# Attention score stacks of float32r parts made on the chip, in place of bfloat16 parts passed through DRAM

## The edit

The parts are two instead of three, each float32r. A query stack holds the parts (high, high, low) and a key stack (high, low, high), so that one product of 58 rows gives what main and rest gave. VectorE masks off the high part, GpSimd (for the first chunk of tokens VectorE) subtracts it for the low one, and GpSimd copies the high one. TensorE then multiplies the parts with 0/1 selection matrices (`spread`), which puts them on the rows of the stack in PSUM, together with the ALiBi rows from small tables, and ScalarE copies the bank into the stack (`place`). The tables are set up by VectorE and GpSimd at the start. The queries of the projection are read from the keys' x with a step of 2, and x is so ordered on the host that this fits both cores of a batch. The negated maximum goes in two float32 parts. The orders of the engines are strings in the file, one letter per task, in place of the scheduler. Of the strings only the start of TensorE's is shown.

```diff
-PARTS = 3
...
-Q_MAIN, K_MAIN = (0, 0, 1), (1, 0, 0)
-Q_REST, K_REST = (0, 1, 2), (2, 1, 0)
...
+PARTS = 2
+K_PARTS, Q_PARTS = (0, 1, 0), (0, 0, 1)
+assert set(zip(Q_PARTS, K_PARTS)) == {(i, j) for i in range(PARTS) for j in range(PARTS) if i + j < PARTS}
+PRODUCT_ROWS = len(K_PARTS) * D
+ALIBI_ROWS, MAX_ROWS = PARTS * NCH, PARTS
+FIXED_ROWS = ALIBI_ROWS + MAX_ROWS
+STRIP_ROWS, SCORE_ROWS = PRODUCT_ROWS + ALIBI_ROWS, PRODUCT_ROWS + FIXED_ROWS
+assert SCORE_ROWS <= HALF
+HIGH_BITS = 0xFFFFF000
...
-FULL_BUFFERS, BUFFERS = 3, 4
+FULL_BUFFERS, HIGH_BUFFERS, BUFFERS = 2, 2, 3
+SPREADS = [step for c in range(NCH) for step in (("k", c, 0, 0), ("q", c, 0), ("k", c, 0, 1), ("k", c, 1, 0), ("q", c, 1), ("k", c, 1, 1))]
...
+def needed_spreads(c, g):
+    return [x for x, step in enumerate(SPREADS) if (step[0] == "q" and step[1:] == (c, stack_half(g))) or (step[0] == "k" and step[1] <= c and step[2:] == (stack_half(g), g % PLACED_PAIRS))]
...
-def plan(later_ns=LATER, told=None):
...
-ORDER, RING_ITEMS, PLANNED_NS = plan()
...
+IN_ORDER = {
+    "pe": ("kqkwwkqpppssppssksTsppppptwpscspcsvswswswtscsskscsqtscstvvsscpcsvskppcsvvscpcpsvvspotcssvcswscvoocsvvscvvoscvYsctssvscyc"
...
+ORDER = {engine: order_of(engine) for engine in IN_ORDER}
...
-    scr_q = nc.dram_tensor("q_parts", (KC, STORED, D, H // KC // 2, 2, TQ), BF16, kind="Internal").ap()
-    scr_k = nc.dram_tensor("k_parts", (KC, STORED, D, H // KC // 2, 2, T), BF16, kind="Internal").ap()
...
-        rest = {e: m.sb(f"rest_{e}", [P, CH]) for e in ("dve", "pool")}
-        parts = m.sb("parts", [P, BUFFERS, STORED, CH], BF16)
-        k_stack = m.sb("k_stack", [P, 2, H // 2, T], BF16)
-        q_stack = m.sb("q_stack", [P, 2, NCH, H // 2, CW], BF16)
+        high = m.sb("high", [P, HIGH_BUFFERS, CH])
+        parts = m.sb("parts", [P, BUFFERS, PARTS, CH], F32R)
+        spread_by = m.sb("spread_by", [P, len(KINDS), KC, 2, HALF], F32R)
+        k_table = m.sb("k_table", [P, NCH, P], F32R)
+        q_table = m.sb("q_table", [P, KC, 2, P], F32R)
+        offset = m.sb("key_offset", [P, CH], F32R)
+        chunk = m.sb("chunk_rows", [P, NCH], F32R)
+        k_stack = m.sb("k_stack", [P, H // 2, T], F32R)
+        q_stack = m.sb("q_stack", [P, NCH, H // 2, CW], F32R)
...
+        def high_parts(eng, name):
             w = split_place(name)
...
             eng.wait_ge(ring_free[SLOT[name]], FREE[name])
...
+            if w >= HIGH_BUFFERS:
+                wait_low(eng, SPLITS[w - HIGH_BUFFERS])
+                wait_copied(eng, SPLITS[w - HIGH_BUFFERS])
+            eng.tensor_scalar(high[:, w % HIGH_BUFFERS].bitcast(U32), full[:, w % FULL_BUFFERS].bitcast(U32), HIGH_BITS, None, ALU.bitwise_and).then_inc(high_done, 1)
+        def low_parts(eng, key, name):
+            w = split_place(name)
+            parts_free(eng, w)
+            eng.wait_ge(high_done, HIGHS.index(name) + 1)
+            eng.tensor_tensor(parts[:, w % BUFFERS, 1], full[:, w % FULL_BUFFERS], high[:, w % HIGH_BUFFERS], ALU.subtract).then_inc(low_done[key], 1)
+        def copy_parts(eng, name):
+            w = split_place(name)
+            parts_free(eng, w)
+            eng.wait_ge(high_done, HIGHS.index(name) + 1)
+            eng.tensor_copy(parts[:, w % BUFFERS, 0], high[:, w % HIGH_BUFFERS]).then_inc(copy_done, 1)
...
-            def store_parts(name):
-                w = split_place(name)
-                u, c = w % BUFFERS, name[1]
-                sp.wait_ge(split_done[u], w // BUFFERS + 1)
-                if name[0] == "k":
-                    dst = scr_k[name[2]].rearrange("s d h e t -> (d h e) s t")[:, :, c * CH:(c + 1) * CH]
-                    sp.dma_start(dst, parts[:, u]).then_inc(parts_stored[u], 16)
...
-            def load_stack(split, stack, src, main_at, rest_at, sem):
-                w = split_place(split)
-                sp.wait_ge(parts_stored[w % BUFFERS], 16 * stores_up_to(w))
-                for e in range(2):
-                    rows = src[:, :, :, e].rearrange("s d h t -> (s d) h t")
-                    row = product_row(e)
-                    for half, at in ((MAIN_HALF, main_at), (REST_HALF, rest_at)):
-                        sp.dma_start(stack[row:row + PARTS * D, half], rows[at * D:(at + PARTS) * D]).then_inc(sem, 16)
-            def load_keys(c, o):
-                heads, tokens = half_heads(o), slice(c * CH, (c + 1) * CH)
-                load_stack(("k", c, o), k_stack[:, :, heads, tokens], scr_k[o][..., tokens], K_MAIN_AT, K_REST_AT, k_in[c * KC + o])
...
-                    pe.wait_ge(k_in[c * KC + o], STACK_LOADS)
-                    pe.wait_ge(q_in[c * KC + o], STACK_LOADS)
+                if (t, s, first) == (0, 0, 0):
+                    pe.wait_ge(placed, max(needed_spreads(c, g)) + 1)
                 width = strip_width(c, t, s)
                 jj = g * (HG // 2) + first // 2
                 for e in range(2):
-                    mm = pe.matmul(banks[e][:, 0:width], q_stack[half_rows(e), MAIN_HALF, c, jj, t * P:(t + 1) * P],
-                                   k_stack[half_rows(e), MAIN_HALF, jj, s * CH:s * CH + width], start=True, stop=True)
+                    mm = pe.matmul(banks[e][:, 0:width], q_stack[half_rows(e, STRIP_ROWS), c, jj, t * P:(t + 1) * P],
+                                   k_stack[half_rows(e, STRIP_ROWS), jj, s * CH:s * CH + width], start=True, stop=True)
+                mm.then_inc(ring_ready, 1)
+            def spread(x):
+                stack, c, o, *z = SPREADS[x]
+                name = split_of(SPREADS[x])
+                u = split_place(name) % BUFFERS
+                banks = [ring_bank(("spread", x, y)) for y in range(2)]
+                wait_low(pe, name)
+                wait_copied(pe, name)
+                if x == 0:
+                    pe.wait_ge(tables_set, 1)
+                for i in z or range(KC):
+                    cols = slice(0, CH) if z else slice(i * CW, (i + 1) * CW)
+                    for part in (0, 1, None):
+                        for y in range(2):
+                            rows = half_rows(y, HALF)
+                            if part is None:
+                                by = k_table[rows, c] if z else q_table[rows, o, i]
+                                moved = offset[rows] if z else chunk[rows, c:c + 1].broadcast_to([HALF, CW])
+                            else:
+                                by = spread_by[rows, KINDS.index((stack, part)), i].rearrange("p e n -> p (e n)")
+                                moved = parts[rows, u, part] if z else parts[rows, u, part, o * CW:(o + 1) * CW]
+                            mm = pe.matmul(banks[y][:, cols], by, moved, start=part == 0, stop=part is None)
                 mm.then_inc(ring_ready, 1)
...
-                for pieces in zip(bank_pieces(n, 0), bank_pieces(n, 1)):
-                    for half in (MAIN_HALF, REST_HALF):
-                        for e, (j, i, q0, cols, at) in enumerate(pieces):
-                            jj = g * (HG // 2) + j // 2
-                            last[e] = pe.matmul(banks[e][:, at:at + cols], k_stack[half_rows(e), half, jj, i * P:(i + 1) * P],
-                                                q_stack[half_rows(e), half, c, jj, q0:q0 + cols],
-                                                start=half == MAIN_HALF, stop=half == REST_HALF and i < BLK * c)
+                pairs = list(zip(bank_pieces(n, 0), bank_pieces(n, 1)))
+                masked = [k for k, pieces in enumerate(pairs) if pieces[0][1] >= BLK * c]
+                for k, pieces in enumerate(pairs):
                     for e, (j, i, q0, cols, at) in enumerate(pieces):
-                        if i >= BLK * c:
-                            last[e] = pe.matmul(banks[e][:, at:at + SPAN], late_keys[half_rows(e)], ident[half_rows(e), HALF * e:HALF * e + SPAN], start=False, stop=True)
+                        jj = g * (HG // 2) + j // 2
+                        last[e] = pe.matmul(banks[e][:, at:at + cols], k_stack[half_rows(e, SCORE_ROWS), jj, i * P:(i + 1) * P],
+                                            q_stack[half_rows(e, SCORE_ROWS), c, jj, q0:q0 + cols], start=not k or not masked, stop=not masked)
+                for k in masked:
+                    for e, (j, i, q0, cols, at) in enumerate(pairs[k]):
+                        last[e] = pe.matmul(banks[e][:, at:at + SPAN], late_keys[half_rows(e, HALF)], ident[half_rows(e, HALF), HALF * e:HALF * e + SPAN],
+                                            start=False, stop=k == masked[-1])
...
                 if kind == "k":
                     b = b_all[:, KC + name[2]:KC + name[2] + 1]
-                    act.activation(full[:, w % FULL_BUFFERS], bank, ACT.Identity, bias=b)
-                    first = K_STORED.index(0)
-                    act.activation(parts[:, u, first:first + 2], bank.unsqueeze(1).broadcast_to([P, 2, CH]), ACT.Identity, bias=b).then_inc(ring_free[SLOT[name]], 1)
-                else:
-                    first = Q_STORED.index(0)
```

(130 more changed lines are left out.)

390 lines of the change are left out of this document (109 added, 281 removed), and 3 rows, old and new, of the table WORK.

## The program it belongs to

```python
def reference(x, W_attn, b_attn, W_proj, b_proj, temperature, weight):   # x: (4, 2048, 256) float32, 16 heads of 16
    q, k, v = jnp.split(x @ W_attn + b_attn, 3, axis=-1)
    att = jnp.einsum('bqhd,bkhd->bhqk', q, k) / math.sqrt(16) / temperature
    att = att + jnp.where(causal, slopes[:, None, None] * rel, -jnp.inf)   # ALiBi and causal mask
    y = jnp.einsum('bhqk,bkhd->bqhd', softmax(att), v).reshape(4, 2048, 256)
    x = layernorm(x + y @ W_proj + b_proj)
    scale = max(mean(abs(weight)), 1e-5)
    return layernorm(x + x @ (clip(round(weight / scale), -1, 1) * scale).T)
```

## Baseline

| | |
|---|---|
| median of 3 runs | 317.52 us (316.88 to 318.56) |
| the profiled execution, its own time | 316.01 us |
| span of its slowest core (core 2) | 314.2 us (the cores: 305.6 to 314.2) |
| TensorE busy (matmuls) | 277.5 us, 88% |
| VectorE busy | 225.9 us, 72% |
| ScalarE busy | 193.0 us, 61% |
| GpSimd busy | 54.2 us, 17% |
| moved by DMA | 26.64 MB |

### One profiled run, no edit

One profiled execution on the slowest core, in us unless ns is written; L12 is line 12 of the kernel. 1 busy time (PEld: TensorE's weight loads), 2 busy tenths in 40 slices (PEclk: granted clock), 3 DMA queues, 4 the chain that ended last, 5 costly groups with the idle time before them and its releaser, 6 DMA issues.

```text
span 314.2 us, 9063 instructions; the slowest of 8 cores (305.6 to 314.2 us)
## 1 busy us (share of the span) xinstructions
PE 277.5 (88%) x3438; PEld 143.6 (46%) x3438; DVE 225.9 (72%) x608; ACT 193.0 (61%) x394; POOL 54.2 (17%) x117
## 2 busy tenths in 40 slices
PE   7797398689597999997999999999999999999973
PEld 5464164336344454443444544354444444554542
DVE  0363633868447899998999999999999994242233
ACT  1556017445327777775767776877777778777720
POOL 0018104600155431000000010000003000222122
PEclk9799569959979999999999999999999999999998
DMA  5988959716995394871000000000001000000010
GB/s 139 233 237 156 320 133 189 174 58 172 204 170 143 107 253 129 183 155 19 3 3 4 2 3 2 1 4 2 3 4 33 5 2 3 2 19 33 20 35 33
DMA packets 31626, 26.64 MB, mean 85 GB/s; under 512 B 3040, under 2 KB 30176, under 8 KB 31584
## 3 DMA queue, kind: packets, MB, share of 16 engines
q1 hardware_dynamic: 31584, 26.06, 34.5%
HBM read 18.62 MB, written 7.34 MB: 83 GB/s over the span
## 4 chain that ended last, share of the span: by engine, by line
PE 49%; SPq 14%; DMA 13%; DVE 10%; issue 6%; ACT 5%; POOL 1%; POOLq 0%; ACTq 0%; DVEq 0%
PE p_score L760 15%; PE p_out L787 14%; PE p_ring L735 7%; SPq L630 6%; DMA k_parts<-parts 6%; DVE strip_max L1019 5%; PE p_ring L796 4%; DMA x<-in_x 3%; PE p_ring L706 2%; SPq L650 2%; DMA q_stack<-q_parts 2%; PE p_ring L716 2%; DVE unused L1027 2%; PE p_ring L836 1%; ACT probs L911 1%
## 5 line engine op out<-in xcount | busy, mean ns | idle before, releaser
L911 ACT ACTIVATE probs<-p_score 128x512 f32<-128x512 f32 (+1 forms) x288 | 150.5, 571 | 57.0 <-PE p_score L760 37.4
L1019 DVE TENSOR_REDUCE strip_max<-p_ring 128x1 f32<-128x512 f32 x192 | 118.4, 683 | 8.0 <-PE p_ring L735 7.3
L760 PE MATMUL p_score<-q_stack,k_stack 64*128 64x256 bf16 (+3 forms) x1280 | 88.0, 257 | 3.1 <-DMA q_stack<-max_t 1.4
L787 PE MATMUL p_out<-probs,v_ext 128*17 128x256 f32 (+3 forms) x1280 | 85.1, 355 | 0.2 <-ACT probs L911 0.2
L1027 DVE CUSTOM_DVE_ANT_0 unused<-p_ring,late_strip 128x256 bf16<-128x256 f32 (+1 forms) x128 | 64.3, 553 | 23.0 <-PE p_ring L735 22.5
L735 PE MATMUL p_ring<-k_stack,q_stack 64*128 64x512 bf16 (+1 forms) x320 | 59.6, 370 | 12.7 <-DMA q_stack<-q_parts 4.1
L760 PEld LDWEIGHTS p_score<-q_stack,k_stack 64*128 64x128 bf16 x1280 | 48.1, 95 | 40.0 <-ACT probs L911 29.5
L735 PEld LDWEIGHTS p_ring<-k_stack,q_stack 64*128 64x128 bf16 x320 | 16.8, 93 | 48.3 <-issue 15.2
L787 PEld LDWEIGHTS p_out<-probs,v_ext 128*17 128x17 f32 x1280 | 24.5, 96 | 31.3 <-issue 15.1
L558 POOL CAST max_parts<-neg_max 128x8 bf16<-128x8 f32 x12 | 2.3, 189 | 122.7 <-DVE neg_max L1038 122.7
L766 PE MATMUL p_score<-ident,late_keys 64*128 64x64 bf16 x256 | 21.2, 193 | 0.0
(11 more groups left out here) (71 smaller groups left out, 209.6 us busy)
## 6 DMA issues: line engine op xcount, KB each, us to landing
k_stack<-k_parts SPq DMA_DIRECT2D x32, 192.0 KB, 5.2
k_parts<-parts SPq DMA_DIRECT2D x8, 512.0 KB, 5.9
q_stack<-q_parts SPq DMA_DIRECT2D x32, 96.0 KB, 4.6
x_keys_t<-in_x_t SPq DMA_DIRECT2D x4, 512.0 KB, 6.2
k_stack<-in_k_fixed SPq DMA_DIRECT2D x8, 256.0 KB, 6.9
q_parts<-parts SPq DMA_DIRECT2D x8, 256.0 KB, 5.8
x_queries_t<-in_xq_t SPq DMA_DIRECT2D x4, 256.0 KB, 7.2
q_stack<-in_q_fixed SPq DMA_DIRECT2D x8, 128.0 KB, 7.0
```

Of the source, the lines that this page charges most:

```text
L760: last[e] = pe.matmul(banks[e][:, at:at + cols], k_stack[half_rows(e), half, jj, i * P:(i + 1) * P], q_stack[half_rows(e), half, c, jj, q0 ...
L787: mm = pe.matmul(p_out[j * OUT_ROWS:j * OUT_ROWS + VALUE_COLS, q0:q0 + cols], v_ext[:, i, g * HG + j], probs[n % PROB_SLOTS][:, at:at + co ...
L911: act.activation(probs[n % PROB_SLOTS][:, first:first + cols], p_score[m % SCORE_SLOTS][:, 0:cols], ACT.Exp).then_inc(exp_done, 1)
L1019: dve.tensor_reduce(dst, p_ring[:, SLOT[item]], AX.X, ALU.max).then_inc(strips_free, 1)
```

## Expected

TensorE and VectorE were taken as nearly full from 100 to 240 us, then TensorE alone. TensorE's sum, 277.5 to about 262 us, less some 5 for the clock, plus about 22 idle, gave 282 us (264 to 308).

## Measured

Change in run time: -1.4%.

The changed kernel takes 313.04 us (312.63 to 313.59, 4 runs) beside 317.2 us (316.61 to 318.56, 4 runs) of the kernel before in the same rounds: a ratio of 0.9864, 95% interval 0.9827 to 0.9901. The gain is clear of the noise, but it is under 2%, which counts as the same here. All times and ratios are of runs free of a disturbance of a die's clock, which leaves out one of four runs with bfloat16 stacks, one of five with the spreads of the last two chunks cut, and two of four of the kernel before without its round trip, whose other two times are both given.

A forecast was written before the change was run, and what follows sets the result against it.

The forecast's parts named there:

- The strips begin earlier and VectorE's holes before 100 us close by 30 us, so the maxima end near 225 us: Before 100 us: without the round trip strips begin some 10 us earlier, about 30 of VectorE's 48 idle us close.
- Halving the wide score products takes 35 us off TensorE, if float32r costs what bfloat16 does: On TensorE: the 256-wide score products, 69.2 us, are halved in number, which takes 35 us off at equal product times.
- Strips stay as they are on TensorE: TensorE's products for the strip maxima: the forecast gave them no change in its sum.
- The spreads hold about 20 us, at most 29: On TensorE: 24 new spreads of three to six pairs each add at most 29 us, about 20 when they overlap.
- TensorE's sum falls to about 257 us with the clock, and about 22 us stay idle: TensorE's whole span: its sum goes from 277.5 to about 262 us, less some 5, with about 22 us idle.
- The low clock of the start costs TensorE some 5 us less: First 100 us: some 5 us that the low clock costs there come off TensorE's sum.
- ScalarE near 204 us, no bound: ScalarE loses 15 us of copied parts, gains 24 placings of about 1.1 us, and does not bound the kernel.
- The way to the slower side: float32r weights load like float32 ones: Weight loads of 216 ns or extra passes grow scores and strips by 40 to 60 us, about 345 us; slower 0.10.

## Looking back

### Why the prediction was wrong

The measured time is 313.0 us, a ratio of 0.9864, where 282 us (264 to 308) was forecast. The direction was right, the size was not: 4 us came instead of 35, a change under 2%, to which the forecast had given a chance of 0.02.

**Main cause.** TensorE's sum was to fall by 20 us and rose by 11.1, from 277.5 to 288.6, and VectorE's, full beside it, rose from 225.9 to 232.9. Halving the wide score products took only 17 us off TensorE, while the 0/1 selection products that fill the stacks (the spreads) added 30.9 and the products for the maxima (the strips) 12.9. From 160 to 260 us TensorE and VectorE were both full before (98.1 and 98.4 us of 100) and still are (97.7 and 95.9). Three cuts of the changed kernel show that they hold it together. Taking 22.5 us off TensorE (stacks in bfloat16) made it 7.6 to 10.8 us faster, taking 47.2 us off VectorE (half of each full strip reduced) 3.8 to 6.2 us, and both together 22.5 to 23.1 us (289.93 us), more than the 11.4 to 17.0 us of the two added. The first figure of each pair is by the ratio to the kernel before, the second by the difference of the times. When only one engine is relieved, the other takes over.

**Step by step.**
- *The strips begin earlier and VectorE's holes before 100 us close by 30 us, so the maxima end near 225 us.* This step failed. The strips did begin earlier, at 26 us instead of 33, and the DMA share fell from 0.76 to 0.18. But VectorE's busy time in the first 100 us grew by 8.9 us only (51.9 to 60.7), and its last maximum came at 266.8 us instead of 261.6 (the forecast had read 258). The holes had been put down to DMA; once it was gone, TensorE was busy 89.4 of the first 100 us with projections, spreads and strips, and 20.8 of VectorE's 39.3 idle us there were waits for TensorE's strips. With the stores and their wait taken out of the kernel before, its time was 311.8 and 315.0 us, beside 312.9 to 316.0, and its first strip began at 33.28 us instead of 33.26.
- *Halving the wide score products takes 35 us off TensorE, if float32r costs what bfloat16 does.* Mis-sized: they fell from 69.2 to 52.2 us, 17 us. The same products on bfloat16 stacks held 44.0 us, so 8.2 of the missing 18 us are float32r. The rest is that a group of four products costs more than half of a group of eight: 0.33 us to the next block, in bfloat16, against 0.55.
- *Strips stay as they are on TensorE.* Put at nothing, though float32r runs them too: they grew from 59.6 to 72.5 us. On bfloat16 stacks the wide ones fell back from 61.6 to 50.0, so this is float32r.
- *The spreads hold about 20 us, at most 29.* They hold 30.9 us.
- *TensorE's sum falls to about 257 us with the clock, and about 22 us stay idle.* The sum was 31 us too low, which is the 31 us by which the time was missed. The three terms above miss by 42; what was left alone fell, above all the mask products, 21.2 to 12.5 us, and the values products, 85.1 to 80.3. The idle time, 22.8 us, was right by luck: with the sum at 266.1 us (bfloat16 stacks) the kernel still took 302.3 us, with 33.7 us idle. It is no constant, it grows when VectorE takes over.
- *The low clock of the start costs TensorE some 5 us less.* The direction was right: the mean granted clock of the slowest core went from 0.952 to 0.983.
- *ScalarE near 204 us, no bound.* It was 202.0 us.
- *The way to the slower side: float32r weights load like float32 ones.* The slow load came true, its price did not. One load took 185 ns, against 95 in bfloat16. It was priced at 40 to 60 us and 345 us of time; taking float32r out gave 22.5 us on TensorE and 7.6 to 10.8 us of time. Nor do the forecast's own terms give 345: 277.5 + 20 for the spreads - 5 for the clock + 40 to 60, with 22 us idle and 2 from span to time, is 357 to 377. The Trainium skill says in "TensorE: Matmul & The Clock Gate", section "Weight-path perf modes", that the fast weight load is on for 128 weights of a type other than FP32; the trace agrees if float32r counts as FP32, with 94 ns in bfloat16 and 187 ns in float32r in products run alone.

### What to carry to other kernels

When two engines are both full in the longest stretch, price a change by what it does to both: here 22.5 us off one and 47.2 off the other gave 7.6 to 10.8 and 3.8 to 6.2 us alone, and 22.5 to 23.1 together. Work moved off DMA onto the fullest engine is a purchase, and idle time that is put down to DMA must be tested against what that engine will do once the DMA is gone. A type with a slower weight load has to be priced in the order the kernel runs, in groups of two or four products, not by long rows of equal ones: a float32r pair of 512 columns took 0.236 us in a long row and 0.34 us in the kernel.

### What the runs showed of the hardware

- Fewer products can be slower. With 128 of 192 spread products left out the granted clock between 20 and 60 us fell from 0.91 to 0.74, a value projection of 8 matmuls took 3.68 us instead of 1.95, and the kernel took 317.73 us, 1.0078 of the kernel before. In one execution seven cores took 310.3 to 315.4 us, and the one that kept 0.91 there took 305.6. With 64 left out, in the later chunks alone, the clock was 1.00 there and the ratio 0.9898.
- In a long row, a pair of float32r products on the two halves of the rows took 0.116 us at 64 columns and 0.118 at 128; in bfloat16 it took 0.034 and 0.060. At 512 columns the two are 0.236 and 0.220 us.
- The copy of two banks into a stack, 128x1024 float32 to float32r on ScalarE, took 1014 ns, and masking 128x512 to its high bits on VectorE 422 ns in the median.
